# GNN kernel: a second fold bank, earlier additions, moved node steps, masks times sh stored in layer 0, and no filler matmuls

### What does this kernel compute?

```python
h = relu(layernorm(x)); x = x + L0(h)   # segment_sum(edge_weight * h[src], dst), then two products
h = relu(layernorm(x)); x = x + L1(h)   # segment_sum((h @ W2.T)[src], dst), then relu
h = relu(layernorm(x)); x = x + L2(h)   # segment_sum(relu(h[src] + edge_emb), dst), then MLP with layernorm
h = relu(layernorm(x)); x = x + L3(h)   # tensor products, below

# L3, per edge: tpw from an MLP of edge_attr_16 (R3), sh = edge_attr_4
m0e = tpw[:, 0] * x0 * sh0[:, None] + tpw[:, 3] * einsum('ecx,ex->ec', x1, sh1) * inv3
m1e = tpw[:, 1][:, :, None] * x0[:, :, None] * sh1[:, None, :] + tpw[:, 2][:, :, None] * x1 * sh0[:, None, None]
msg0, msg1 = segment_sum(m0e, rcv), segment_sum(m1e, rcv)
```

### What does the change do?

Folds of odd groups in layers 0 and 1 go to a second PSUM bank (a part of `ps_tp`), whose former use, the transpose of a node block, goes to a part of `ps_node`; `pe_node_a` therefore also waits for the copy of that transpose. VectorE does the addition at the head of a group and no longer between its two `node` calls, and loads the registers of the window starts earlier. In layer 2 and 3, node steps, folds and additions stand at other places. The products of mask and `sh` that layer 3 needs are made by VectorE in layer 0, stored to DRAM group by group and loaded in layer 3, where VectorE builds no masks. Layer 3's sums of squares ride in the same 256 columns as the plain sums, so that one addition goes. The bf16 matmuls on zeros go (`WARM`).

```diff
 EARLY_A, EARLY_LO, EARLY_Z = 3, 4, 5
-ADDED_LATE = ((-2,), (), (-1,), (1,), (), (3,))
+ADDED_LATE = ((-2,), (), (-1,), (), (), (3,))
 EARLY_BANK = (0, 3, 2)
 
 
-WARM = (4, 2)
+WARM = (0, 0)
 
 LAG = 2
 RING = 3
...
+        hot4_dram = nc.dram_tensor("hot4", [NI + 1, NG, P, 3 * 4 * WIN], F32, kind="Internal").ap()
...
+        hot4_stage = arena[:, 11 * MW:14 * MW].rearrange("p (t k w) -> p t k w", t=RING * 3, k=4)
...
-        ps_acc = ps_fold[:, :, 0:WIN]
+        def fold_tile(l, k, nw):
+            return ps_tp[:, 2:4, 0:WIN] if l < 2 and nw == 1 and k % 2 else ps_fold[:, :, 0:WIN]
+        def turned(l):
+            return ps_tp[:, 0:2, :] if l >= 2 else ps_node[:, 1, :].rearrange("p (c n) -> p c n", c=2)
 
         ps_up = ps_tp[:, 2:4, :].rearrange("p c n -> p (c n)")
...
-        def sp_sh(sp, half, i, it, nw):
+        def sp_sh(sp, half, i, used):
 
 
             t0, n, groups = HALVES[half]
-            if it is not None:
-                sp.wait_ge(hot_ready, (it * NG + groups[-1] + 1) * nw)
+            if used is not None:
+                sp.wait_ge(*used(groups[-1] + 1))
                 pass_waits(sp)
             sp.dma_start(sh[:, t0:t0 + n, :], io["sh"][:, bass.ds(i * TPI + t0, n), :]).then_inc(sh_in[half], 16)
 
-        def sp_edges(sp, l, it, i, more):
...
+                if l == 0 and nw == 1:
+                    for half in range(2):
+                        sp_sh(sp, half, i + 1, lambda k: (hot4_made, i * NG + k))
...
+            if l == 3 and nw == 1:
+                pe.wait_ge(hot4_in[k % RING], (it - a) * 32 + (k // RING) * 16 + 16)
+            else:
+                pe.wait_ge(hot_ready, (it * NG + k) * nw + (w + 1))
 
...
             pe.wait_ge(parts_out, g + 1 + NG * nw)
-            pe.wait_ge(added, g + NG * nw)
+            pe.wait_ge(added, g - 1 + NG if l < 2 and nw == 1 else g + NG * nw)
             for c in range(2):
-                mm = pe.matmul(ps_acc[:, c, :], parts[0:n * WIN, k % 2, c * P:(c + 1) * P], stacked[0:n * WIN, :],
+                mm = pe.matmul(fold_tile(l, k, nw)[:, c, :], parts[0:n * WIN, k % 2, c * P:(c + 1) * P], stacked[0:n * WIN, :],
                                start=True, stop=True, skip_group_check=True)
...
+            if l < 3:
+                pe.wait_ge(t_ht, n if l < 2 else 2 * NB + 1)
...
-            pe_transpose(pe, ps_tp[:, 0:2, :], h_new).then_inc(t_tp, 1)
+            pe_transpose(pe, turned(l), h_new).then_inc(t_tp, 1)
...
-            pe_z(pe, i, 3)
-            pe_fold(pe, it, 0, 0, 1)
+            pe_z(pe, i, 3, (0, 1))
+            pe_fold(pe, 2, it, 0, 0, 1)
+            pe_z(pe, i, 3, (2,))
+            pe_fold(pe, 2, it, 1, 0, 1)
             node(6)
             pe_sum(pe, 2, it, 2, 0, 1)
-            pe_fold(pe, it, 1, 0, 1)
             node(7)
 
...
-                    [(8, pe_node_a), (12, pe_turn_y), (14, pe_second), (20, pe_turn), (22, pe_up)],
+                    [(8, pe_node_a), (12, pe_turn_y), (16, pe_second), (22, pe_turn), (23, pe_up)],
                     [(8, pe_node_a), (16, pe_turn_y), (18, pe_second)]]
...
             part = q * nw + (w + 1)
+            if l == 0 and nw == 1:
+                slot = ring_of(k)
+                ve.wait_ge(hot_part, part)
+                ve.wait_ge(sh_in[k // 3], i * 16 + 16)
+                ve.wait_ge(hot4_out[k % RING], (i * 2 + k // RING) * 16 + 16)
+                pass_waits(ve)
+                ve.tensor_tensor(hot4_stage[:, slot:slot + n, :, :], hot[:, t0:t0 + n, :].unsqueeze(2).broadcast_to([P, n, 4, WIN]),
+                                 sh[:, t0:t0 + n, :].unsqueeze(3).broadcast_to([P, n, 4, WIN]), ALU.mult).then_inc(hot4_made, 1)
+                ve.wait_ge(hot4_made, i * NG + k + 1)
...
-            ve.tensor_tensor(acc[:, :, bass.ds(start, WIN)], acc[:, :, bass.ds(start, WIN)], ps_acc,
+            ve.tensor_tensor(acc[:, :, bass.ds(start, WIN)], acc[:, :, bass.ds(start, WIN)], fold_tile(l, k, nw),
                              ALU.add).then_inc(added, 1)
...
-            ve.wait_ge(o_sqd, b + 1)
-            ve.tensor_tensor(o_sq[0:m, :], o_sq[0:m, :], h_new[0:m, :], ALU.add).then_inc(o_summed, 1)
...
-                    [(7, sums_in), (9, ve_first), (11, ve_layer_norm), (15, ve_second), (16, ve_stats), (18, ve_scale)],
-                    [(7, sums_in), (11, ve_poly_a), (12, ve_poly_b), (13, ve_poly_c), (20, ve_node_sums)]][l]
-
-        def load_starts(ve, i, n):
-
-            regs = ve_base_regs
-            ve.reg_load(regs[0:min(n, 4)], base_i[0:1, bass.ds(i * BPAD, min(n, 4))])
-            if n > 4:
-                ve.reg_load(regs[4:n], base_i[0:1, bass.ds(i * BPAD + 4, n - 4)])
-            return [ve.snap(r, min_val=0, max_val=NCOL - WIN) for r in regs[0:n]]
+                    [(7, sums_in), (9, ve_first), (11, ve_layer_norm), (17, ve_second), (18, ve_stats), (20, ve_scale)],
+                    [(7, sums_in), (10, ve_poly_a), (11, ve_poly_b), (13, ve_poly_c), (20, ve_node_sums)]][l]
+        def load_first_starts(ve, i):
...
             if l == 2 and first:
                 ve_r_lo(ve, i, 0)
+            if first:
+                load_first_starts(ve, i)
             if l < 3:
                 ve_hot(ve, l, it, 0, 0, 1)
                 ve_hot(ve, l, it, 1, 0, 1)
             for k in range(NG):
-                if l == 2:
-                    ve_msg(ve, i, it, k)
-                    if k == 3:
-                        ve_add(ve, l, it, 0, 0, 1, starts[2])
-                    if k == 5:
-                        ve_add(ve, l, it, 2, 0, 1, starts[4])
-                    if k in KEPT:
-                        ve_r_lo(ve, *next_kept(i, k))
-                if l < 3 and k + 2 < NG:
-                    ve_hot(ve, l, it, k + 2, 0, 1)
-                if k == 0 and l < 3:
-                    starts = load_starts(ve, i, NG)
-                for m in MLP_REST_AT[l][k]:
-                    ve_r3_lo(ve, l, i, m)
-                if l < 2 and k == EARLY_LO:
-                    ve_early_lo(ve, it)
-                if l == 3:
-                    if k == 0:
-                        ve_hot(ve, l, it, 0, 0, 1)
-                    ve_u(ve, i, it, k, 1)
-                node(2 * k)
-                if l == 3 and k + 1 < NG:
-                    ve_hot(ve, l, it, k + 1, 0, 1)
-                if k == 0 and l == 3:
-                    starts = load_starts(ve, i, NG)
-                if l == 2:
-                    for g in ADDED_LATE[k]:
-                        if g >= 0 or not first:
-                            ve_add(ve, l, it, g, 0, 1, starts[g + LAG])
-                elif k >= LAG or not first:
-                    ve_add(ve, l, it, k - LAG, 0, 1, starts[k])
-                node(2 * k + 1)
-                if l < 2 and k == EARLY_Z:
-                    ve_early_out(ve, it)
+                {0: ve_group_early, 1: ve_group_early, 2: ve_group_2, 3: ve_group_3}[l](ve, l, i, it, k, node, first)
+                if k == 1:
+                    load_last_starts(ve, i)
+                if k == 4:
+                    load_first_starts(ve, i + 1)
+        def ve_group_early(ve, l, i, it, k, node, first):
+            if k >= LAG or not first:
+                ve_add(ve, l, it, k - LAG, 0, 1, start_of(ve, k))
+            if k + 2 < NG:
+                ve_hot(ve, l, it, k + 2, 0, 1)
+            for m in MLP_REST_AT[l][k]:
+                ve_r3_lo(ve, l, i, m)
+            if k == EARLY_LO:
+                ve_early_lo(ve, it)
+            node(2 * k)
+            node(2 * k + 1)
+            if k == EARLY_Z:
+                ve_early_out(ve, it)
+        def ve_group_2(ve, l, i, it, k, node, first):
+            if k == 3:
+                ve_msg(ve, i, it, 3, (0, 1))
+                ve_add(ve, l, it, 0, 0, 1, start_of(ve, 2))
+                ve_msg(ve, i, it, 3, (2,))
+                ve_add(ve, l, it, 1, 0, 1, start_of(ve, 3))
+                node(6)
+                node(7)
+                ve_r_lo(ve, i, 5)
+                ve_hot(ve, l, it, 5, 0, 1)
+                return
+            ve_msg(ve, i, it, k)
+            if k == 5:
+                ve_add(ve, l, it, 2, 0, 1, start_of(ve, 4))
+            if k in KEPT:
+                ve_r_lo(ve, *next_kept(i, k))
+            if k + 2 < NG:
+                ve_hot(ve, l, it, k + 2, 0, 1)
+            node(2 * k)
+            for g in ADDED_LATE[k]:
+                if g >= 0 or not first:
+                    ve_add(ve, l, it, g, 0, 1, start_of(ve, g + LAG))
+            node(2 * k + 1)
+        def ve_group_3(ve, l, i, it, k, node, first):
+            ve_u(ve, i, it, k, 1)
+            if k >= LAG or not first:
+                ve_add(ve, l, it, k - LAG, 0, 1, start_of(ve, k))
+            node(2 * k)
+            node(2 * k + 1)
...
+        def act_hot4_out(act, i, k):
+            t0, n = GROUPS[k]
+            act.wait_ge(hot4_made, i * NG + k + 1)
+            act.dma_start(hot4_dram[bass.ds(i, 1), k, :, 0:n * 4 * WIN].rearrange("a p n -> (a p) n"),
```

(80 more changed lines are left out.)

40 lines of the change are left out of this document (21 added, 19 removed).

### What did one profiled run look like?

The page is one execution under the profiler, slowest core; times in us unless marked ns, Lnnn a source line. Parts: engine busy times, 40 slices in busy tenths (PEclk is TensorE's granted clock), DMA queues, the critical chain, the costliest instruction groups (busy, mean ns, idle before and its releaser), DMA issues.

```text
span 5041.5 us, 116615 instructions
## 1 busy us (share of the span) xinstructions
PE 4352.1 (86%) x29963; PEld 2830.1 (56%) x29963; DVE 2823.7 (56%) x7953; ACT 2159.2 (43%) x4605; POOL 3277.7 (65%) x3346
## 2 busy tenths in 40 slices
PE   2889899989799999998899999999978888888883
PEld 1444444444455555555566666666656666666662
DVE  5344444444333333333566666666657888888886
ACT  2455555555455555554555555555541111111110
POOL 0777766676577777776666666666637767667761
PEclk7889989999898999998899999999988888888886
DMA  5555555555466666665555555555535555555552
GB/s 192 152 156 160 155 154 156 153 161 155 137 189 191 185 190 188 189 188 168 161 150 148 153 154 151 150 151 154 152 107 154 153 151 149 147 153 152 149 149 77
DMA packets 498849, 791.98 MB, mean 157 GB/s; under 512 B 157173, under 2 KB 366454, under 8 KB 498678
## 3 DMA queue, kind: packets, MB, share of 16 engines
q0 software_dynamic: 159936, 436.95, 30.8%
q1 hardware_dynamic: 199094, 181.07, 12.2%
q10 hardware_dynamic: 139776, 173.47, 10.5%
HBM read 636.96 MB, written 154.14 MB: 157 GB/s over the span
## 4 chain that ended last, share of the span: by engine, by line
PE 58%; issue 12%; DVE 10%; POOL 8%; DMA 5%; DVEq 3%; ACT 3%; SPq 1%; ACTq 0%; POOLq 0%
POOL rows L553 8%; PE ps_fold L644 7%; PE ps_sum L623 7%; PE ps_edge L904 5%; PE ps_edge L669 4%; PE ps_node L569 4%; PE ps_edge L680 3%; PE ps_edge L688 3%; PE ps_edge L689 3%; PE ps_edge L685 3%; PE ps_edge L687 3%; PE ps_node L570 3%; DMA rows<-table,idx 3%; PE ps_sum L632 3%; PE ps_sum L627 2%
## 5 line engine op out<-in xcount | busy, mean ns | idle before, releaser
L553 POOL DMA_INDIRECT rows<-table,idx x3332 | 3275.3, 983 | 1579.5 <-issue 1045.9
L1518 ACT COPY parts<-ps_sum 96x256 f32<-96x256 f32 (+1 forms) x1176 | 429.0, 365 | 1647.7 <-PE ps_sum L632 987.6
L644 PEld LDWEIGHTS ps_fold<-stacked,parts 96*128 96x128 f32 (+1 forms) x4704 | 654.3, 200 | 572.7 <-issue 379.1
L644 PE MATMUL ps_fold<-stacked,parts 96*128 96x32 f32 (+1 forms) x4704 | 744.0, 282 | 232.2 <-DVE acc L1109 208.8
L1109 DVE TENSOR_TENSOR acc<-acc,ps_fold 128x64 f32 x1176 | 258.4, 220 | 741.3 <-PE ps_fold L644 641.6
L623 PE MATMUL ps_sum<-rows,hot 128*32 128x256 f32 x4998 | 585.7, 410 | 24.0 <-DMA rows<-table,idx 22.7
L669 PE MATMUL ps_edge<-arena,m_sums 128*128 128x384 f32 (+1 forms) x882 | 431.7, 603 | 52.7 <-DMA arena<-in_rbf 52.3
L904 PE MATMUL ps_edge<-zeros,ident 128*128 128x512 bf16 x1470 | 459.0, 427 | 0.0
L1154 DVE SCALAR_TENSOR_TENSOR rows<-ps_edge,ew,rows 128x256 f32<-128x256 f32 x539 | 260.8, 484 | 322.8 <-PE ps_edge L689 311.5
L1561 ACT ACTIVATE rows<-rows 128x768 f32<-128x768 f32 (+1 forms) x294 | 237.6, 808 | 376.5 <-DVE rows L1154 376.5
L623 PEld LDWEIGHTS ps_sum<-rows,hot 128*32 128x32 f32 x4998 | 135.6, 111 | 324.0 <-issue 274.0
(11 more groups left out here) (199 smaller groups left out, 7821.3 us busy)
## 6 DMA issues: line engine op xcount, KB each, us to landing
r<-arena ACTq DMA_DIRECT2D x294, 192.0 KB
r_sb<-r SPq DMA_DIRECT2D x294, 192.0 KB
rows<-table,idx POOLq DMA_INDIRECT x3332
zg<-zg_stage ACTq DMA_DIRECT2D x98, 384.0 KB
early_sb<-zg SPq DMA_DIRECT2D x98, 384.0 KB, 4.7
arena<-in_raw SPq DMA_DIRECT2D x296, 96.0 KB
h_t_in<-h_t ACTq DMA_DIRECT2D x196, 128.0 KB
early_sb<-in_raw SPq DMA_DIRECT2D x196, 96.0 KB
```

Of the source, the lines that this page charges most:

```text
L553: pool.indirect_dma_start(rows[:, t, :], None, table[l], bass.IndirectOffsetOnAxis(ap=idx[:, t:t + 1], axis=0)).then_inc(rows_in[k], 16)
L644: mm = pe.matmul(ps_acc[:, c, :], parts[0:n * WIN, k % 2, c * P:(c + 1) * P], stacked[0:n * WIN, :], start=True, stop=True, skip_group_che ...
L1518: act.copy(parts[0:n * WIN, k % 2, :], ps_parts[0:n * WIN, :]).then_inc(parts_out, 1)
```

### How long did it take before?

| | |
|---|---|
| time, median of 3 runs | 5033.61 us (5026.01 to 5036.93) |
| profiled execution: its own time | 5043.4 us |
| profiled execution: span | 5041.5 us |
| TensorE busy | 4352.1 us, 86% |
| GpSimd busy (indirect DMAs) | 3277.7 us, 65% |
| VectorE busy | 2823.7 us, 56% |
| ScalarE busy | 2159.2 us, 43% |
| granted TensorE clock, mean | 0.89 |
| DMA | 791.98 MB, 157 GB/s |

### What did the forecast say?

The prediction took GpSimd's gathers, 21.7 us an iteration, as the floor of all layers, with TensorE binding layer 2. Terms 59 + 5 + 85 + 45 = 194 us gave 5034 - 194 = 4840 us; no range, only a slower end near 5200 us.

### Did it help?

| | before | after |
|---|---|---|
| time, median | 5035.27 us (5026.01 to 5040.14, 4 runs) | 4837.73 us (4830.24 to 4841.87, 4 runs) |
| span of the profiled execution | 5041.5 us | 4828.4 us |
| DMA traffic | 791.98 MB | 901.98 MB |

A forecast was written before the change was run, and what follows sets the result against it.

The forecast's parts named there:

- forecast 59 us less: Layer 0: second bank, early additions and missing fillers remove waits, 1.2 us in each of 49 iterations, 59 us.
- GpSimd's pace: Time GpSimd needs for an iteration's 17 gathers; layer 1's 21.7 us was taken as the floor of all four layers.
- fit into a VectorE that is 41% busy: Layer 0: the new products, about 3.2 us an iteration, were to find room on VectorE.
- forecast 5 us less: Layer 1: already at the floor of GpSimd's gathers, so only about 5 us to gain.
- forecast 45 us less: Layer 2: bound by TensorE, 92% busy; moved node steps recover perhaps half of its 2 us idle an iteration, 45 us.
- forecast 85 us less: Layer 3: masks and products, 4.7 us an iteration, leave VectorE; 85 us counted, with TensorE close to binding.
- VectorE's 82%: Layer 3: VectorE's busy share before the change, beside TensorE's 86%, each said to wait for the other.
- The cap by GpSimd's pace: Layer 3: GpSimd's floor limits the gain to 2.2 us an iteration, 108 us in all.
- The slower end that the prediction named: Layers 0 and 1: low clock without fillers nearly doubles 15 us of matmuls an iteration; kernel near 5200 us; no chance given.

### Why was the prediction right in its total and wrong in its steps?

The forecast was 4840 us and the kernel took 4838, but its terms missed by as much as 70 us and cancelled: that the total came out is luck.

**Layer 0: forecast 59 us less, measured 11 us more.** The second fold bank, the early additions and the missing fillers were to bring the layer to GpSimd's pace. Without the products of mask and `sh` the layer did come there: 1037 us from the first to the last store against 1117 before, and with 48 iterations between 49 stores that is 1037 / 48 = 21.6 us an iteration, where 21.7 was forecast. The failed step is that the new products of mask and `sh` "fit into a VectorE that is 41% busy". They cost 91 us. With products of the same size on VectorE but no stores and no loads the layer took 1097 us, so 60 us are VectorE's and 31 belong to stores and loads, for which the forecast counted nothing. A share of busy time didn't show it: three products stand ahead of the block's statistics at the start of an iteration, ScalarE's root waits for those, the copy of the sums stands behind the root, and TensorE waits 3.0 us for the copy.

**Layer 1: forecast 5 us less, measured 4.6 us less.** It was at GpSimd's pace before.

**Layer 2: forecast 45 us less, measured 102 us less.** The forecast gave half of TensorE's idle time back to the moved node steps. These alone make 24 us: with only them put back the layer took 1209 us instead of 1185. The other 78 us come from two folds placed among the products, with their additions, by a mechanism that the forecast didn't have. In the old order TensorE waited 1.13 us behind a fold, a sum and a fold, and in 38 of 43 iterations the granted clock fell to 0.50 there; with one fold moved ahead it stayed at 1.00 behind a longer wait of 1.39 us. An iteration of the old order took about 27.5 us with the fall and 26.0 in the five cases without it, and one with only the folds and additions moved 25.6: so some 57 of the 78 us are the clock and the rest the order itself. The mean clock of 0.94 before the change was the hint: in a layer 92% busy it can be a full fall in nearly each iteration. The Trainium skill (TensorE: Matmul & The Clock Gate, section "HAM oscillation — how this bites in real kernels") describes loops in which waits throw the clock back in every pass; the trace agrees in 38 of 43 passes, with a wait for ScalarE of 1.13 us, where the page's example has longer waits for DMA.

**Layer 3: forecast 85 us less, measured 112 us less, and 11 in the end behind it.** The mechanism was wrong. Masks and products off VectorE were to give it; with them back on VectorE, and the additions late again, the layer took 1047 us, as after the change (1048). VectorE was 89% busy there, and the 65.8 us in 700 that TensorE waited for its `u` fitted into GpSimd's pace. The main cause is the loads of the window starts: with masks and late additions back already, putting these loads back ahead of an addition raised the layer from 1047 to 1125 us. Before the change they took 1.2 us in VectorE's queue, TensorE waited 1.91 us for the addition behind them, and the clock fell afterwards. In that run the wait was 0.96 us, and the clock decided what it cost: the iterations that passed it at full clock took 21.6 us, against 21.3 without the loads, and those with the longest falls up to 24.4. The polynomial's steps and the second sum per block made the other 34 us. These shares were found by putting the parts back in one order; what masks and products off VectorE would have given with the loads at their old place wasn't tried. The forecast read VectorE's 82% as a limit; what counted was what it did just ahead of one addition. The cap by GpSimd's pace held: 21.3 us an iteration now.

On the loads, the Trainium skill (Runtime: NRT & Kernel Launch, section "Instruction fetch mechanics") gives about 200 ns a register for a TENSOR_LOAD, even in bulk. For six registers that would be 1.2 us, an estimate from the page, whose loads are the runtime's own from HBM, while these read SBUF in the kernel's loop; the trace agrees in size, with 1.2 us in VectorE's queue.

**The slower end that the prediction named** was the clock without the fillers (the bf16 matmuls on zeros) in layer 0. The clock did fall, from 0.91 to 0.75, and in sum it cost nothing: with the fillers back the clock was 0.92 and layer 0 took 1127.5 us against 1128.5. The chain through VectorE and ScalarE set the pace there, and without the products GpSimd, which came to 21.6 us an iteration at a clock of 0.75.

So the gain (197.5 us by the medians, 213 between the two profiles) is mostly the register loads (78 us), the two folds in layer 2 (78), the polynomial's steps and single sum (34) and the node steps of layer 2 (24). Another 80 us in layer 0 were gained too, and the stored products took them back and more. With masks and products made in layer 3 again and nothing stored, the kernel took 4752 us, and with late additions in layer 3 as well 4725.

Open: why a few iterations escape the fall of the clock; how layer 0's 80 us divide among the second bank, the early additions, the fillers and the register loads, and how the 31 us divide between the stores' traffic and their waits in ScalarE's queue. None of these was tried.

### What carries over to other kernels?

Before giving work to an engine that is half idle, look at what stands behind it in that engine's queue at that place: here some 3.2 us of products an iteration on a VectorE 41% busy cost 1.2 us an iteration of the whole. Before taking work from a busy engine, ask which wait ends on it: once the register loads had moved, taking 4.7 us of masks and products an iteration off VectorE bought nothing, while moving 1.2 us of register loads bought 1.6, most of it because TensorE's clock no longer fell behind a wait. A mean clock a little below 1 in a busy loop is worth a look in short stretches of the trace, as one fall in nearly each pass can be what a layer loses. Where a few passes escape the fall, comparing them with the others prices it without another run.

### What did the runs show of the hardware?

- Register loads of six values took 1.2 us in VectorE's queue and left the engine idle for 0.97 us ahead of the addition (28.1 us in 29 iterations of layer 3 before the change), with nothing in the busy time to show for it.
- The granted clock went from 1.00 to 0.50 (2.4 to 1.2 GHz) behind a wait of only 1.13 us where a fold, a sum and a fold came before it, in 38 of 43 iterations, and stayed at 1.00 in the other five behind the same wait. It stayed at 1.00 behind a wait of 1.39 us where only a fold and a sum came directly before. One such fall cost about 1.5 us in layer 2 (27.5 against 26.0 us an iteration).
- GpSimd's pace for gathers hardly moved with the load: one gather took 946 ns in the median at 157 and at 187 GB/s, with VectorE at 56% either way, and an iteration of 17 took 21.3 us with VectorE 89% busy.
